# Windowed attention between two expert stages: the second batch's scores three places later, gathers split around an rstd, four K masks instead of eight

## What was changed

The second batch's eight pairs keep their order but stand three places later (places 11 to 18), and what is beside them is placed anew: the statistics, normalise and transpose of a quad have places of their own, the router and dispatch of the first batch keep places 12 to 15. GpSimd issues the first four of the second quad's eight gathers before the rstd of norm 10, and the other four after it; it also normalises quad 12 and adds the output bias (`B_BIAS`) to x ahead, so that VectorE adds once. K is masked into four tiles instead of eight (mask h takes heads h and h + 4), all by ScalarE without the copy `bk1_s`; the scores take q and K in two halves of 64 rows, each half into a bank of its own, so both banks serve one pair and a pair's scores wait for the shift of the pair before. v is projected with the even or the odd heads' columns alone.

```diff
@@ -210,13 +212,13 @@
         beside[35] = [("NSTATS", 2 * QUADS)]
         beside[41] = [("NORMALISE", 2 * QUADS)]
         beside[42] = [("TURN", 2 * QUADS), ("NSTATS", 2 * QUADS + 1)]
-        beside[43] = [("B_QK", 0)]
+        beside[43] = [("B_QK", 0), ("B_BIAS", 0)]
         beside[44], beside[45] = [("B_K_MASK", 0)], [("B_K_MASK", 1), ("NORMALISE", 2 * QUADS + 1)]
-        beside[46] = [("B_V", 0)]
+        beside[46] = [("B_V", 0), ("B_BIAS", 1)]
...
-    plan += [("GATHER", 2 * d + 2), ("GATHER", 2 * d + 3)]
+    plan += [("GATHER", 2 * d + 2), ("GATHER" if m else "GATHER_SOME", 2 * d + 3)]
...
-K_ACT, K_DVE = range(0, 4), range(4, 8)
+B_GAP = 3
...
+
     beside = {0: [("TURN", 2 * QUADS + 1)], 1: [("B_QK", 1), ("B_K_MASK", 2)], 2: [("B_K_MASK", 3)], 3: [("B_V", 1)],
-              4: [("COMBINE", 2), ("STEPS", 2 * QUADS + 2)], 6: [("TURN", 2 * QUADS + 2), ("B_QK", 2), ("B_K_MASK", 4)],
-              7: [("B_K_MASK", 5), ("B_V", 2), ("COMBINE", 3), ("STEPS", 2 * QUADS + 3)],
-              9: [("TURN", 2 * QUADS + 3), ("B_QK", 3), ("B_K_MASK", 6), ("STEPS", g)],
-              10: [("B_K_MASK", 7)], 11: [("B_V", 3)], 12: [("TURN", g), ("ROUTER", g), ("NSTATS", g + 1)],
-              13: [("NORMALISE", g + 1), ("TURN", g + 1)], 14: [("ROUTER", g + 1), ("ROUTE_ALL", 2)],
+              4: [("COMBINE", 2), ("NSTATS", 2 * QUADS + 2), ("GATHER_REST", 3)],
+              6: [("NORMALISE", 2 * QUADS + 2)], 7: [("TURN", 2 * QUADS + 2)],
+              8: [("B_QK", 2), ("B_K_MASK", 4), ("B_BIAS", 2), ("B_K_MASK", 5)],
+              9: [("COMBINE", 3), ("NSTATS", 2 * QUADS + 3), ("B_V", 2)],
+              10: [("NORMALISE", 2 * QUADS + 3), ("NSTATS", g)], 11: [("TURN", 2 * QUADS + 3), ("NORMALISE", g)],
+              12: [("NSTATS", g + 1), ("B_QK", 3), ("B_K_MASK", 6), ("TURN", g)],
+              13: [("NORMALISE", g + 1), ("B_K_MASK", 7), ("B_BIAS", 3), ("TURN", g + 1), ("ROUTER", g)],
+              14: [("B_V", 3), ("ROUTER", g + 1), ("ROUTE_ALL", 2)],
               15: [("EXP", 2), ("RANK", 2), ("SLOTS_ALL", 2), ("SCATTER", 2)],
-              16: [("WEIGH_ALL", 2)], 17: [("NSTATS", g + 2)]}
-    for t in range(pairs + 5):
-        if t < pairs:
-            plan.append(("S", t))
-        for kind, lag in (("T", 2), ("O", 4), ("W", 3), ("Y", 5)):
-            if 0 <= t - lag < pairs:
-                plan.append((kind, t - lag))
-        if t < pairs:
-            plan.append(("E", t))
-        if t >= 5 and (t - 5) % QT == QT - 1:
-            plan.append(("ADD", (t - 5) // QT))
+              20: [("WEIGH_ALL", 2), ("NSTATS", g + 2)]}
+    place = [p + B_GAP * (p >= 2 * QT) for p in range(pairs)]
+    for t in range(place[-1] + 6):
+        for kind, lag in (("S", 0), ("T", 2), ("O", 4), ("W", 3), ("Y", 5), ("E", 0)):
+            if t - lag in place:
+                plan.append((kind, place.index(t - lag)))
+        if t - 5 in place and place.index(t - 5) % QT == QT - 1:
+            plan.append(("ADD", place.index(t - 5) // QT))
         plan += beside.get(t, [])
     return plan
 
 
+
+POOL_QUADS = (QUADS, QUADS + 1, 3 * QUADS)
...
-            if g in (QUADS, QUADS + 1):
-                eng.wait_ge(s_normed_pool, QT * (g - QUADS + 1))
+            if g in POOL_QUADS:
+                eng.wait_ge(s_normed_pool, QT * (POOL_QUADS.index(g) + 1))
             else:
-                eng.wait_ge(s_normed, QT * (min(g, QUADS - 1) + 1 + max(g - QUADS - 1, 0)))
+                eng.wait_ge(s_normed, QT * max(min(g, QUADS - 1) + 1, len([q for q in range(g + 1) if q not in POOL_QUADS])))
...
+                if g < 2 * QUADS:
+                    pool.wait_ge(s_ring2, RING2["XT", 1, 1] + 1)
+                else:
+                    pool.wait_ge(s_norm_t, g - 2 * QUADS - 1)
+                    pool.wait_ge(s_scattered[c // 2], 16 * PICKS * BTILES)
...
-                if kind in ("NSTATS", "STEPS"):
+                if kind == "NSTATS":
                     norm_pool(pool, n)
+                if kind == "NORMALISE" and n in POOL_QUADS:
+                    normalise(n)
+                if kind == "B_BIAS":
+                    add_b_bias(n)
                 if kind == "SCATTER":
                     scatter(n)
                 if kind == "GATHER":
                     gather(n)
+                if kind == "GATHER_SOME":
+                    gather(n, range(0, QT // 2))
+                if kind == "GATHER_REST":
+                    gather(n, range(QT // 2, QT))
...
+            def add_b_bias(c):
+                wait_normed(pool, 2 * QUADS + c)
+                x4 = xs[:, c * QT:(c + 1) * QT, :]
+                nc.gpsimd.tensor_tensor(x4, x4, b_bout.unsqueeze(1).to_broadcast([P, QT, DIM]), ALU.add).then_inc(s_bbias, 1)
...
-            def b_k_copy(c):
+            def b_k_mask(c, masks):
+                act.wait_ge(s_bconst, 1)
                 act.wait_ge(s_bqk, 2 * c + 2)
-                if c:
-                    act.wait_ge(s_bkd, len(K_DVE) * c)
-                nc.scalar.activation(bk1_s, ps[:, b_banks(c)[1], :], ACT.Identity, bias=b_bin[:, 1:2]).then_inc(s_bk1, 1)
-
-            def b_k_mask(c, heads):
-                act.wait_ge(s_bconst, 1)
-                for h in heads:
+                for h in masks:
...
-                        src = ps[lanes, b_banks(c)[k], :].rearrange("p (w g e d) -> p w g e d", w=4, g=B_PAIRS, e=2)[:, :, :, e, :]
+                        src = ps[lanes, b_banks(c)[k], 0:2 * DIM].rearrange("p (w g d) -> p w g d", w=4, g=B_PAIRS)
...
-            def b_k_mask(c, heads):
-                dve.wait_ge(s_bk1, c + 1)
-                if c >= 2:
-                    dve.wait_ge(s_bs, QT * (c - 1))
-                for h in heads:
-                    nc.vector.tensor_scalar(bk_s[c % 2][:, h, :], bk1_s, mask_s[:, h:h + 1], None, ALU.mult)\
-                        .then_inc(s_bkd, 1)
 
...
-                s = ps[:, 2 + p % 2, :].rearrange("p (h k) -> p h k", h=B_HEADS)
+                s = ps[:, 2:4, 0:B_MASKS * WIN].rearrange("p g (m k) -> p g m k", m=B_MASKS)
+                halves = lambda v: v.rearrange("p (g m) -> p g m", g=2)
                 if p >= 3:
                     dve.wait_ge(s_bpt, p - 2)
-                chain.add(nc.vector.tensor_reduce(b_mx[:, p % 2], s, AX.X, ALU.max))
+                chain.add(nc.vector.tensor_reduce(halves(b_mx[:, p % 2]), s, AX.X, ALU.max))
                 max_at = chain.n
                 take(2)
                 dve.wait_ge(s_dve, max_at)
-                nc.vector.tensor_tensor(b_p[:, p % 3], s, b_mx[:, p % 2].unsqueeze(2).to_broadcast([P, B_HEADS, WIN]),
+                nc.vector.tensor_tensor(b_p[:, p % 3].rearrange("p (g m) k -> p g m k", g=2), s,
+                                        halves(b_mx[:, p % 2]).unsqueeze(3).to_broadcast([P, 2, B_MASKS, WIN]),
                                         ALU.subtract).then_inc(s_bshift, 1)
...
+                dve.wait_ge(s_bbias, c + 1)
                 chain.settle()
-                chain.add(nc.vector.scalar_tensor_tensor(out=x4, in0=ps[:, 5, :].rearrange("p (t d) -> p t d", t=QT),
-                                                         scalar=2.0, in1=x4, op0=ALU.mult, op1=ALU.add))
-                chain.settle()
-                nc.vector.tensor_tensor(x4, x4, b_bout.unsqueeze(1).to_broadcast([P, QT, DIM]), ALU.add)\
-                    .then_inc(s_badd, 1)
+                nc.vector.scalar_tensor_tensor(out=x4, in0=ps[:, 5, :].rearrange("p (t d) -> p t d", t=QT),
+                                               scalar=2.0, in1=x4, op0=ALU.mult, op1=ALU.add).then_inc(s_badd, 1)
...
-                if kind == "STEPS":
-                    steps = norm_steps(dve, chain, n)
-                if kind == "TURN":
+                if kind == "NSTATS":
+                    for _ in steps:
+                        pass
+                    steps = stats_steps(dve, chain, n)
+                if kind in ("TURN", "NORMALISE"):
                     for _ in steps:
                         pass
                 if kind == "B_V":
                     b_v(n)
-                if kind == "B_K_MASK":
-                    b_k_mask(n // 2, K_DVE[2 * (n % 2):2 * (n % 2) + 2])
-                dispatch(kind, n)
+                dispatch(kind, n, steps)
...
+                w_v = b_win[:, 2 * DIM:3 * DIM].rearrange("p (g e d) -> p g e d", g=B_PAIRS, e=2)
                 for k in range(2):
                     if k == 0:
                         pe.wait_ge(s_bq_c, c + 1)
                     else:
-                        pe.wait_ge(s_bk1, c + 1)
-                        pe.wait_ge(s_bk_c, len(K_ACT) * (c + 1))
+                        pe.wait_ge(s_bk_c, B_MASKS * (c + 1))
                     for w in range(4):
                         at_col = col + (4 * k + w) * WIN
                         for e in range(2):
-                            ins = nc.tensor.matmul(ps[WIN * e:WIN * (e + 1), b_banks(c)[k], w * P:(w + 1) * P],
```

(52 more changed lines are left out.)

## The computation

```python
x = x + attn_a(layernorm(x))      # causal, 16 heads
x = x + ffn(layernorm(x))         # 8 experts, the best 2 of each token
x = x + attn_b(layernorm(x))      # below
x = x + ffn(layernorm(x))         # the same experts again

def attn_b(x):                    # seen as batches of 512; H, W, S = 8, 64, 32; hd = 16
    xw = jnp.roll(x, -S, axis=1).reshape(-1, W, D)          # windows of 64 tokens
    q, k, v = heads(jnp.split(xw @ in_proj_w.T + in_proj_b, 3, axis=-1))
    scores = jnp.einsum('nhqd,nhkd->nhqk', q, k) * (1.0 / np.sqrt(hd))
    o = jnp.einsum('nhqk,nhkd->nhqd', softmax(scores), v)
    o = merge(o) @ out_w.T + out_b
    o = jnp.roll(o, S, axis=1)
    return o + o
```

## Baseline

| | before |
|---|---|
| median of 3 runs | 647.67 us |
| profiled execution, its own time | 646.34 us |
| span of that execution | 644.3 us |
| busy PE / DVE / ACT / POOL | 75 / 66 / 56 / 34 % |
| granted clock, 410 to 420 us | 1.00 |
| granted clock, 430 to 440, 450 to 460, 490 to 500 us | 0.72, 0.52, 0.50 |
| first scores of attention B on TensorE | 403.60 us |
| projections of q and k of quad 2 (4 matmul records, granted clock low) | from 430.66 us, 3.78 us |
| normalise of one tile on GpSimd (in attention A), mean | 0.797 us |
| bias add of attention B on VectorE (x_rolled<-x_rolled,b_bout), mean | 0.692 us |

### Profiler output for the unedited kernel

How to read it: one execution, slowest core, us unless ns; L and a number is a source line. 1 busy time by engine, 2 the same in 40 slices (tenths; PEclk the granted TensorE clock), 3 DMA queues, 4 the chain that set the end, 5 groups by cost and what they waited for, 6 DMA issues and landing times.

```text
span 644.3 us, 12735 instructions
## 1 busy us (share of the span) xinstructions
PE 482.6 (75%) x4019; PEld 297.3 (46%) x4020; DVE 423.0 (66%) x1065; ACT 359.9 (56%) x866; POOL 222.2 (34%) x310
## 2 busy tenths in 40 slices
PE   1778889888898988868886988966975297868800
PEld 0243232332333332227886986423453186768800
DVE  3697887888889798306563788748568247547712
ACT  1456877777676665766564667524431077636600
POOL 2316152231308136712044460540003602717144
PEclk9997999999999999998688999979786589979965
DMA  7451854109232001130014331110000231243212
GB/s 130 120 154 36 179 152 121 51 3 149 90 109 67 2 2 35 34 95 9 18 62 131 84 79 31 46 30 0 2 1 25 69 84 34 91 122 98 77 41 69
DMA packets 60048, 44.04 MB, mean 68 GB/s; under 512 B 7941, under 2 KB 56453, under 8 KB 59973
## 3 DMA queue, kind: packets, MB, share of 16 engines
q1 hardware_dynamic: 55888, 34.85, 21.6%
q0 software_dynamic: 4096, 8.40, 4.5%
HBM read 22.45 MB, written 20.58 MB: 67 GB/s over the span
## 4 chain that ended last, share of the span: by engine, by line
PE 38%; issue 22%; POOL 14%; DVE 12%; ACT 7%; DMA 4%; SPq 1%; DVEq 1%; POOLq 0%; ACTq 0%
PE ps L1786 9%; POOL expert_rows L1006 8%; PE ps L1953 6%; PE ps L1767 6%; ACT probs L1148 5%; PE ps L1958 4%; POOL block_rows L1016 4%; DVE tile_max L1388 4%; PE ps L1732 3%; DVE x_rolled L1446 2%; PE ps L1685 1%; DMA x_rolled<-in_x 1%; DMA block_rows<-expert_rows 1%; PE ps L1746 1%; DMA expert_rows<-x_normed,slot 1%
## 5 line engine op out<-in xcount | busy, mean ns | idle before, releaser
L1388 DVE TENSOR_REDUCE tile_max<-ps 128x2 f32<-128x1024 f32 (+1 forms) x144 | 172.3, 1222 | 29.4 <-PE ps L1746 22.9
L1148 ACT ACTIVATE probs<-ps 128x512 f32<-128x512 f32 (+1 forms) x320 | 154.7, 560 | 62.6 <-PE ps L1767 62.4
L1953 PE MATMUL ps<-block_t,w_of_block 128*128 128x128 f32 x736 | 107.3, 293 | 0.9 <-issue 0.8
L1953 PEld LDWEIGHTS ps<-block_t,w_of_block 128*128 128x128 f32 x736 | 99.5, 210 | 1.8 <-issue 1.8
L1544 DVE SCALAR_TENSOR_TENSOR hidden<-ps,b_of_block,silu 128x128 f32<-128x128 f32 x184 | 56.0, 346 | 65.8 <-ACT silu L1273 43.4
L1767 PE MATMUL ps<-stacked_k_q 54*128 54x512 bf16 (+3 forms) x384 | 82.7, 334 | 20.8 <-ACT probs L1148 18.8
L1006 POOL DMA_INDIRECT expert_rows<-x_normed,slot x64 | 63.0, 985 | 90.0 <-DVE slot L703 47.4
L1016 POOL DMA_INDIRECT block_rows<-expert_results,slot x64 | 61.1, 954 | 77.4 <-DMA expert_results<-y_s 58.6
L1958 PE MATMUL ps<-w_s,hidden 128*128 x368 | 65.2, 302 | 23.1 <-DVE y_s L1554 22.7
L1786 PE MATMUL ps<-probs,v_ones 128*9 128x512 f32 (+3 forms) x768 | 78.5, 497 | 5.1 <-ACT ctx_s L1156 3.9
L990 POOL TENSOR_SCALAR_AFFINE_SELECT probs<-probs 128x512 f32<-128x512 f32 x64 | 39.9, 635 | 108.1 <-ACT probs L1148 107.9
(11 more groups left out here) (164 smaller groups left out, 622.2 us busy)
## 6 DMA issues: line engine op xcount, KB each, us to landing
qk_parts<-scratch SPq DMA_DIRECT2D x48, 128.0 KB, 2.4
expert_results<-y_s SPq DMA_DIRECT2D x92, 64.0 KB
expert_rows<-zeros SPq DMA_DIRECT2D x2, 1472.0 KB, 9.7
stacked_k_q<-qk_parts SPq DMA_DIRECT2D x8, 288.0 KB, 9.4
w_s<-in_wl SPq DMA_DIRECT2D x1, 2048.0 KB, 8.2
block_rows<-expert_rows SPq DMA_DIRECT2D x4, 512.0 KB, 6.3
block_rows<-expert_rows SPq DMA_DIRECT2D x4, 448.0 KB, 5.2
stacked_k_q<-qk_parts SPq DMA_DIRECT2D x16, 96.0 KB, 2.8
```

What stands on the lines that cost most here:

```text
L1148: nc.scalar.activation(probs[:, k % PROBS, h, 0:w], ps[:, ring2_bank(entry), 0:w], ACT.Exp, scale=A_SCALE).then_inc(s_ring2_read, 1)
L1388: nc.vector.tensor_reduce(dst, src, AX.X, ALU.max, negate=True).then_inc(s_ring1_read, 1)
L1953: return nc.tensor.matmul(ps[:, bank, c % HALF_TILES * P:(c % HALF_TILES + 1) * P], w1_block[:, k % W_BUFS, c * P:(c + 1) * P], x_t[:, k % ...
```

## Timing with the edit

Run time went down by 2.7%.

The changed kernel takes 628.06 us (median of 4 runs, 627.05 to 628.94) against 647.51 us before; the ratio is 0.9733, 95% interval 0.9684 to 0.9782. That is 19.45 us by the medians and some 17 us by the ratio. The profiled execution took 627.63 us with a span of 625.7 us.

A forecast was written before the change was run, and what follows sets the result against it. The prediction took a chain of turns on in-order queues between the expert stages as the bound; 2 + 13 + 4 + 5 - 3 = 21 us before routing, counted as 20, gave 628 us, range 617 to 641.

The forecast's parts named there:

- A chain of turns in in-order queues, not one engine's work: Between the two expert stages: GpSimd, VectorE and TensorE wait in turn on in-order queues; this bounds the kernel.
- Both of VectorE's waits of 6.44 us and the low clock after them go, 13 us: Second batch's chain: empty score places let normalise, transpose and projection overlap the first batch's last pairs, about 13 us.
- Less work on VectorE and halved scores, 4 + 5 us: Before the routing: fewer masks and bias adds on VectorE save about 4 us, scores on two row halves some 5.
- The rstd of norm 10, 2 us earlier: GpSimd, second batch's first quad: four gathers move behind this rstd, which comes some 2 us earlier, at about 424.5.
- The normalise of norm 12 on GpSimd costs 3 us: Before the routing: 4 normalises on GpSimd at 0.8 us each, and in-order waits for them, cost about 3 us.
- The second batch's remaining pairs end under the scatter, at about 495 us: After the routing: second-batch pairs run under the scatter and may end as late as the dispatched rows arrive, near 494.
- The rival: Remaining second-batch pairs become the stage's end, finishing after 515: 652 us; chance of slower by over 1% was 0.05.
- the one us allowed for the tail: End of the stage: second-batch pairs may end about 495, so 20 us was counted instead of the summed 21.

## Review

### Why the forecast time came out, and which of its terms did not

The prediction gave 628 us, 617 to 641, and the kernel took 628.06; the forecast of the whole held, and two terms of its sum did not. That the middle was met to 0.1 us is in part luck, since terms missed in both directions.

**The main cause.** The second expert stage can start only when the first batch is routed, and the routing waits for the norm of the first batch's second quad (norm 13). Its rstd came 65.86 us behind the first gather before and 43.81 us after. It needs two things: the first batch's last add, and an empty queue between that add and the norm. In the table, "old places" is the changed kernel with the order of the kernel before (no empty places, late norms), and "late norms" is the changed kernel with the three empty places kept, but the first batch's norms put back behind the second batch's last projection.

| us behind the first gather | before | changed | old places | late norms |
|---|---|---|---|---|
| first batch's last add on VectorE | 62.85 | 41.05 | 55.34 | 40.52 |
| rstd of norm 13 on GpSimd | 65.86 | 43.81 | 62.54 | 61.41 |

The three empty score places bring the add forward, since in every queue it stood behind the scores of five pairs of the second batch and the projection and masks of both its quads, and now stands behind two pairs and one quad. Taking norm 12 ahead of the second batch's last projection, each step a place from the next, clears the queue. With empty places but the norms of the first batch left behind that projection the kernel took 638.47 us (0.9912 of before); with norm 12 early but no empty places 0.9937 of before; with neither, but everything else of the change, 640.78 us (0.9943); with both 628.06 us (0.9733). One half alone is worth at most 0.3% over neither by the times, which the intervals can't tell from nothing; both are worth 2.1%. The traces say the same more finely: from the first gather to the first dispatched rows, before the second expert stage, the empty places alone take 4.45 us, and both together 17.10.

**A chain of turns in in-order queues, not one engine's work, bounds the part between the two expert stages: right.** TensorE, VectorE and GpSimd all waited in turn, and the change gained 18.6 us of span for 7 and 9 us less work on the first two. The Trainium skill says of this, in Perfetto Trace Analysis, section Tensor Engine Instruction (MATMUL, LD_WEIGHTS): "ACT/DVE/GPSIMD are strict FIFO". The traces agree: with the empty places kept and the norms late, the statistics of norm 13 had their data at 450.87 + 0.68 = 451.55 us and started at 467.22, behind a reduction that waited 9.26 us.

**Both of VectorE's waits of 6.44 us and the low clock after them go, 13 us: the size was near, the reason half right.** The places are worth some 14 us by the times (17.1 in one pair of traces). The waits went. But they had not arisen because nothing of the first batch was left to run beside the second batch's chain, as the prediction had it: before, the first batch's last add came at 469.52 us, after both waits. Its work was left, and stood in the queues behind scores of the second batch. From the first gather to the first dispatched rows the change gains 20.78 us. Of these only 5.14 lie between the rstds of norms 10 and 11, where the first wait was; 9.35 lie between those of 11 and 12, where the second wait was and where the first batch's norm 12 had queued behind the second batch's transpose, projection and K masks, and 4.41 between those of 12 and 13. The low clock went only in part. The projection of q and k of quad 2 takes 1.88 us, in a window of 10 us with a granted clock of 0.95, that of quad 3 still 3.40 us instead of 3.78, and the new plan has low stretches of its own. By windows of the changed kernel (busy PE, PEld, DVE, ACT, POOL; clock; DMA share; GB/s):

```profile
430.00:440.00 10.00, 8.90 (x111) 6.66 (x114) 4.94 (x17) 5.71 (x11) 2.22 (x2) 0.95 0.06 15
440.00:450.00 10.00, 5.36 (x27) 2.76 (x28) 8.29 (x31) 1.87 (x4) 3.05 (x4) 0.74 0.00 0
...
470.00:480.00 10.00, 6.72 (x58) 4.39 (x52) 8.14 (x23) 2.25 (x6) 6.18 (x7) 0.50 0.10 34
```

**Less work on VectorE and halved scores, 4 + 5 us: the step that failed, too large by half.** The kernel before with only four masks, halved scores and half the columns for v took 642.4 us against 644.63, ratio 0.9978 (0.9940 to 1.0016), and 0.20 us less from the first gather to the first dispatched rows. In the old plan this work was worth next to nothing: VectorE's masks stood beside a wait. With eight masks, scores of 512 columns and v from all columns put back, the changed kernel took 627.51 us, ratio 0.9720 (0.9646 to 0.9795), which shows no loss but can't exclude 5 us; its trace has that stretch 4.55 us longer, 2.84 of it because VectorE's two masks of the second batch's last quad, and the wait for the copy they read, stood ahead of the statistics of norm 13. So in the new plan the 9 us were some 4.5 by one pair of traces. What the bias add moved off VectorE is worth was not tested alone. A pair's scores fell to 0.66 us, not to half of 1.08; and since both banks now serve one pair, TensorE waited 9.2 us in six pieces for the shift of the pair before, though what that wait cost is not shown. The Trainium skill, TensorEngine Tiling (Array Packing), section Overview, gives "Up to 2×" for a contraction of 64 or less; here going from two tiles to four gives 1.08 / 0.66 = 1.6 by modelled ends. The prediction added work saved on engines as if it were time on the chain.

**The rstd of norm 10, 2 us earlier, since four gathers no longer stand ahead of it: right.** It comes 3.15 us earlier behind the first gather, at 425.06. With all eight gathers ahead of it again, the first dispatched rows come 2.79 us later behind the first gather.

**The normalise of norm 12 on GpSimd costs 3 us: wrong.** GpSimd is busy with it for 3.17 us, but TensorE waits only 0.41 us for it, and the rstd of norm 13, behind it in GpSimd's queue, starts 0.56 us after its input is ready (452.14 against 451.58).

**The second batch's remaining pairs end under the scatter, at about 495 us: right.** TensorE's last matmuls of them end at 493.2, the scatter's last issue starts at 491.12, and the first dispatched rows are turned at 496.35. The rival, that this tail would become the end of the stage, didn't happen: routing to first rows stays at 33.5 us, and the one us allowed for the tail wasn't needed.

So 628 us came out with terms that missed in both directions. Each taken back alone from the changed kernel, by the traces the places are worth 17.10 us (13 forecast), the cheaper work 4.55 (9, the bias add included), and the split 2.79 (2); the normalise on GpSimd costs at most some 0.6 (3), which was read from its waits and not tested alone. The three sum to 24.44 us and not to the 20.78 measured, because they overlap: the cheaper work pays only where the places have cleared the queue.

### What to carry to other kernels

Where stages of two batches share in-order queues, ask first which batch the next stage waits for, and find its last step: bring forward both its data and its place in every queue, since either alone bought at most 0.3% here and both 2.1%. Leave a place between the steps of a norm that change engines, and count an engine's saved work only where it stands on the chain. What is off the chain before a plan changes can be on it afterwards: four masks for eight, with the cheaper scores and v, took 0.20 us off the time between the first gather and the first dispatched rows in the old plan, and 4.55 in the new one. Put a short operation that others wait for ahead of a row of slow issues (sixteen gathers at 1.25 us each) on the same queue.

### What the runs showed of the hardware

Going from two to four array tiles made the scores 1.6 times and not twice as fast (1.08 to 0.66 us, at a granted clock of 1.00 in both traces), and the shorter plan didn't raise the granted clock: over the nine windows of 10 us from 410 to 500 us its mean is 0.79 before and 0.77 after, with TensorE busy for 7.25 and 7.07 us of 10. With the eight masks and the wide scores put back into the changed kernel it was 0.84.
